# Second-layer v copied in one operation with a transfer for its other half, and refitted orders on all engines

## The chip, the cores and the metric

The kernel runs on all 8 cores of one Trainium2 chip, one program per core on its own part of the data. The time is that of the slowest core, in microseconds (us) on the device. Engines are PE (TensorE), DVE (VectorE), ACT (ScalarE), POOL (GpSimd) and SP (SyncE, which here only issues transfers).

## What is computed

Two layers of the same kind, one along each axis of an image of 4 x 32 x 128 x 64. Each layer normalizes over the 32 channels, joins two neighbouring positions to 64 features, runs a gated linear attention with 4 heads of 32, and adds a transposed convolution of its output to its input.

```python
u = ln4d(x, gamma, beta)                     # over the channels
f = unfold(u)                                # two neighbours: 64 features
q, k, v, r = f @ Wq * Dk**-0.5, f @ Wk, f @ Wv, f @ Wr
gk = log_sigmoid(f @ Wg1 @ Wg2) / 32         # gate
gc = cumsum(gk)                              # within a chunk
o = masked((q * exp(gc)) @ (k * exp(-gc)).T) @ v   # and the state between chunks
o = o / sqrt(mean(o * o) + eps) * gn * (r * sigmoid(r))
y = deconv(o @ Wo) + x                       # then the same along the other axis
```

## The kernel before

Each core holds half an image. It makes the attention of a whole line by masked scores, with no state carried between chunks. The work is cut into **units** of 512 positions (`kh` in the code, 0 to 23) and **groups** (`g`, 0 to 15). Layer 1 has groups 0 to 7 with two units each (0 to 15). Layer 2 has groups 8 to 15 with one unit each (16 to 23): 8 to 11 are the *early* half of each line (units 16 to 19), 12 to 15 the *late* half (units 20 to 23). A late unit attends to its own positions and to those of its early partner.

For each unit: SP loads the features to the ring `F` (`load_group`); PE projects the gate (`project_z`), v, q and k; ACT, DVE and ACT again make the log-sigmoid (`gate_exp`, `cap_gate`, `gate_log`), DVE ends it (`max_gate`) and splits it in a high half (`split_gate_hi`), POOL in a low one (`split_gate_lo`); PE sums it along the line (`sum_gate`); ACT takes the exponentials (`decay_exp_q`, `decay_exp_k`), and DVE multiplies them in (`decay_q`, `decay_k`). In layer 1 SP then spreads q over the heads (`spread_q`). For each group: PE makes the scores (`scores0`, `scores_early`, `scores_late`), DVE masks them (`mask_scores`), PE multiplies with v (`attend0`, `attend_early`, `attend_late`); `square_o`, `mean_square`, `log_ms`, `factor_log` and `factor` make the norm and the silu of r, and POOL multiplies (`gated_out`, for the last group of a layer DVE: `last_out`). `head0(p)` on PE and `store(p)` on DVE give piece p of layer 1's output, on which the norm of layer 2 (`center`, `square_x`, `mean_x`, `var_x`, `log_x`, `exp_x`, `norm_x`, `split_hi`, `split_lo`) works. `keep_clock` is a matmul whose result nobody reads.

Each engine's work stands in an order written out by hand, a list of calls at the end of its block. Engines meet only through semaphores: each call first waits (`wait_ge`) for what it reads and for the buffer that it writes to be free. An engine runs its list in order, so a call that waits holds all behind it.

The v of layer 2 lies in eight buffers. `copy_v(kh)` on ACT copies the accumulator `pGV[:, 1]`. For an early unit b it writes the lower 64 rows of `v[2b]` and the upper 64 rows of `v[2b + 1]`, in two operations; `attend_early` reads those. For the late unit it writes the other two halves, in reversed line order, so that each buffer then holds one early and one late half for `attend_late`.

Of the kernel before, what the change touches and what calls it, by code (L numbers as in the profile page):

```python
# [17 lines left out]
ACT = mybir.ActivationFunctionType  # L18
# [6 lines left out]
H, DH = 4, 32  # L25
# [102 lines left out]
def build(nc, x, xres, const, layers, out):  # L128
    ctx = ExitStack()
    with ctx:  # L130
# [88 lines left out]
        qi_ready, ki_ready = sem("qi_ready"), sem("ki_ready")  # L219
        q_spread = [sem(f"q_spread{m}") for m in range(2)]  # L220
# [84 lines left out]
        def _(sp):  # L305
# [63 lines left out]
            load_group(1); load_group(2); spread_first(0); load_group(3); spread_first(1); spread_q(1); load_group(4)  # L369
            load_group(5); spread_q(2); load_group(6); spread_q(3)  # L370
            sp.wait_ge(k_done, 8)
            load_group(7); spread_q(4); spread_q(5); spread_q(6); spread_q(7); load_group(8); load_group(9)
            load_group(10); load_group(11); load_group(12); load_group(13); load_group(14); load_group(15)
            store_late(0); store_early(); store_late(1); store_late(2); store_late(3)
# [3 lines left out]
        def _(pool):  # L378
# [22 lines left out]
            split_gate_lo(11); split_gate_lo(12); gated_out(2); gated_out(3); split_gate_lo(13); split_gate_lo(14)  # L401
            split_gate_lo(15); gated_out(4); gated_out(5); gated_out(6); split_gate_lo(17); split_gate_lo(18)
            split_gate_lo(19); split_gate_lo(20); gated_out(8); split_gate_lo(21); gated_out(9); split_gate_lo(22)
# [3 lines left out]
        def _(act):  # L407
# [140 lines left out]
            log_x(0); exp_x(0); log_x(1); exp_x(1); split_hi(0); copy_hi(0); split_hi(1); copy_hi(1); gate_exp(0)  # L548
            square_x(2); gate_log(0); copy_v(0); log_x(2); gate_exp(1); exp_x(2); gate_log(1); decay_exp_q(0)
            decay_exp_k(0); copy_v(1); gate_exp(2); square_x(3); gate_log(2); decay_exp_q(1); decay_exp_k(1); copy_v(2)  # L550
            gate_exp(3); log_x(3); gate_log(3); split_hi(2); exp_x(3); decay_exp_q(2); gate_exp(4); decay_exp_k(2)
# [683 lines left out]
```

## Time and profile before

| what | us |
|---|---|
| median of 3 runs | 174.32 (173.35 to 174.48) |
| the profiled execution | 173.46 |
| its span on the slowest core (core 6), first to last instruction | 171.6 |
| spans of the other cores | 169.2 to 171.5 |
| PE, DVE, ACT, POOL busy in the span | 152.0, 146.1, 138.8, 47.6 |

Matmuls are pipelined and their records overlap, so PE's busy time is a little more than the time in which it makes progress; DVE's and ACT's records overlap their neighbours by up to 0.1 us as well. The idle time of an engine is given in the profile together with what ended it.

### The profile page before, as it was taken

Reading aid. Unit: us, or ns where it says so; the run is one execution under the profiler, and the core shown is the slowest. Engines: PE = TensorE matmul, PEld = TensorE weight load, DVE = VectorE, ACT = ScalarE, POOL = GpSimd, SP = SyncE. Lnnn points to the kernel's source line nnn. Section 1 sums busy time; section 2 is a strip of 40 time slices with the busy share of each in tenths; the row PEclk is TensorE's granted clock in tenths of the full one; section 3 lists DMA queues with packets and bytes.
Section 4 is the critical chain, followed back from the end, with each engine's and each line's share of the span. In section 5 each row is a group of like instructions: output and inputs, shape, how many; then the busy total and the mean of one; then the engine's idle time right before and its main releaser. Section 6 shows DMA issues by size and latency. Waiting matters only on the chain. (4 is left out here: it accounts for less than half of the span.)

```text
span 171.6 us, 8127 instructions; the slowest of 8 cores (169.2 to 171.6 us)
## 1 busy us (share of the span) xinstructions
PE 152.0 (89%) x3414; PEld 106.1 (62%) x3414; DVE 146.1 (85%) x259; ACT 138.8 (81%) x267; POOL 47.6 (28%) x46
## 2 busy tenths in 40 slices
PE   0988888789889989999999786998999999899991
PEld 0656666668567768766664654765667675685551
DVE  5259997999999989999997759999999799785682
ACT  2199897999799969978699289999969899859770
POOL 6000023323435233452432200222054031220530
PEclk9999999999999999999999999999999999999999
DMA  4952524123544330200202123002120200000021
GB/s 110 240 152 113 96 52 79 29 61 53 92 91 81 60 71 5 53 14 19 52 0 65 34 42 53 2 8 31 27 34 4 34 4 4 6 6 4 4 80 50
DMA packets 27429, 8.64 MB, mean 50 GB/s; under 512 B 24512, under 2 KB 25504, under 8 KB 27392
## 3 DMA queue, kind: packets, MB, share of 16 engines
q1 hardware_dynamic: 26800, 7.41, 20.8%
q8 instruction: 27, 0.44, 1.1%
q10 hardware_dynamic: 416, 0.35, 0.9%
q0 software_dynamic: 176, 0.35, 0.8%
q14 instruction: 10, 0.08, 0.2%
HBM read 2.63 MB, written 0.52 MB: 18 GB/s over the span
## 5 line engine op out<-in xcount | busy, mean ns | idle before, releaser
L387 POOL TENSOR_TENSOR gate_lo<-gate,gate_hi 128x512 f16<-128x512 f32 x22 | 27.0, 1229 | 88.8 <-DVE gate_hi L672 87.5
L397 POOL TENSOR_TENSOR og<-o_r,fac 128x512 f32<-128x512 f32 x14 | 18.1, 1291 | 28.8 <-ACT fac L532 12.0
L721 DVE TENSOR_TENSOR AT<-pAO,CONST 128x1024 f32<-128x1024 f32 x16 | 19.2, 1214 | 1.5 <-PE pAO L949 1.4
L665 DVE SCALAR_TENSOR_TENSOR gate<-pGV,gln 128x512 f32<-128x512 f32 x24 | 16.4, 684 | 1.4 <-ACT gln L465 1.1
L900 PE MATMUL pQK<-F,Whi 128*128 128x512 f16 (+1 forms) x48 | 16.6, 346 | 0.6 <-DVE ki L710 0.4
L465 ACT ACTIVATE gln<-gcap 128x512 f32<-128x512 f32 x24 | 15.2, 632 | 2.3 <-DVE gcap L658 2.2
L445 ACT ACTIVATE gexp<-pGV 128x512 f32<-128x512 f32 x24 | 14.3, 597 | 2.9 <-PE pGV L885 2.3
L901 PE MATMUL pQK<-F,Wlo 128*128 128x512 f16 (+1 forms) x48 | 16.3, 344 | 0.0
L728 DVE TENSOR_TENSOR AT<-pAO,CONST 128x1024 f32<-128x1024 f32 x12 | 14.6, 1219 | 1.6 <-PE pAO L1005 1.5
L884 PE MATMUL pGV<-Whi,F 128*128 128x128 f16 x96 | 13.3, 219 | 2.3 <-DVE gate L665 1.3
L482 ACT ACTIVATE ek<-pC 128x512 f32<-128x512 f32 x24 | 14.3, 595 | 0.0
L931 PE MATMUL pC<-tri,gate_hi 128*128 128x128 f16 x96 | 13.3, 220 | 1.0 <-POOL gate_lo L387 0.8
L1052 PE MATMUL pAO<-osq,ones 128*128 128x512 f32 x24 | 13.0, 623 | 0.7 <-DVE o_r L743 0.7
L894 PE MATMUL pGV<-Whi,F 128*128 128x128 f16 x96 | 13.4, 220 | 0.2 <-ACT v L455 0.2
L513 ACT ACTIVATE osq<-pAO 128x512 f32<-128x512 f32 x16 | 9.5, 595 | 5.0 <-PE pAO L1043 2.9
L895 PE MATMUL pGV<-Wlo,F 128*128 128x128 f16 x96 | 13.3, 219 | 0.0
L932 PE MATMUL pC<-tri,gate_lo 128*128 128x128 f16 x96 | 13.3, 219 | 0.0
L884 PEld LDWEIGHTS pGV<-Whi,F 128*128 128x128 f16 x96 | 9.1, 97 | 6.7 <-issue 4.2
L885 PE MATMUL pGV<-Wlo,F 128*128 128x128 f16 x96 | 13.3, 219 | 0.0
L696 DVE TENSOR_TENSOR QI<-pQK,eq 128x256 f32<-128x256 f32 (+1 forms) x24 | 12.1, 503 | 1.0 <-ACT eq L476 0.9
L658 DVE TENSOR_SCALAR gcap<-gexp 128x512 f32<-128x512 f32 x24 | 11.7, 487 | 1.2 <-ACT gexp L445 0.9
L502 ACT ACTIVATE rln<-ecap 128x512 f32<-128x512 f32 x16 | 10.0, 628 | 3.1 <-DVE ecap L736 3.1
(163 smaller groups left out, 406.4 us busy)
## 6 DMA issues: line engine op xcount, KB each, us to landing
Qbd<-QI SPq DMA_DIRECT2D x28, 64.0 KB, 2.0
X<-in_x SPq DMA_DIRECT2D x4, 260.0 KB, 6.6
F<-U0hi SPq DMA_DIRECT2D x14, 64.0 KB, 2.5
F<-U0lo SPq DMA_DIRECT2D x14, 64.0 KB, 2.6
XRES<-in_xres SPq DMA_DIRECT2D x1, 512.0 KB, 3.5
F<-U SPq DMA_DIRECT2D x16, 32.0 KB, 2.0
F<-UL SPq DMA_DIRECT2D x12, 32.0 KB, 2.2
CONST<-in_const SPq DMA_DIRECT2D x1, 336.0 KB, 7.6
```

The lines of the kernel that those rows point to most:

```text
L387: nc.gpsimd.tensor_tensor(gate_lo[kh % 2][:], gate[kh % 2][:], gate_hi[kh % 2][:], ALU.subtract).then_inc(gate_lo_ready, 1)
L397: nc.gpsimd.tensor_tensor(og[:, g % PG, :], o_r[g % 2][:], fac[:], ALU.mult).then_inc(og_ready, 1)
L445: nc.scalar.activation(gexp[kh % 2][:], pGV[:, 0], ACT.Exp, scale=-1.0 / UW).then_inc(gexp_ready, 1)
L465: nc.scalar.activation(gln[kh % 2][:], gcap[kh % 2][:], ACT.Ln, bias=1.0).then_inc(gln_ready, 1)
L482: nc.scalar.activation(ek[kh % 2][:], pC[:], ACT.Exp, scale=-1.0).then_inc(ek_ready, 1)
L665: nc.vector.scalar_tensor_tensor(gate[kh % 2][:], pGV[:, 0], -1.0 / UW, gln[kh % 2][:], ALU.mult, ALU.max).then_inc(gate_ready, 1)
L721: nc.vector.tensor_tensor(to[:].rearrange("p (a w q) -> p a w q", w=2, q=OWN), pA[:, x, :].rearrange("p (a q) -> p a q", q=OWN).unsqueeze( ...
L728: nc.vector.tensor_tensor(to[:].rearrange("p (a t) -> p a t", t=w), pA.rearrange("p x (j t) -> p (x j) t", t=w), mask.unsqueeze(1).broadca ...
L884: nc.tensor.matmul(pGV[:, 0, j], tok, Whi[n][:, 0, :], start=True, stop=False)
L894: nc.tensor.matmul(pGV[:, 1, j], tok, Whi[n][:, 1, :], start=True, stop=False)
L900: nc.tensor.matmul(to, Whi[n][:, m, :], moving, start=True, stop=False)
L901: return nc.tensor.matmul(to, Wlo[n][:, m, :], moving, start=False, stop=True)
```

## The change

1. `copy_v` of an early unit is one operation that writes all 128 rows of `v[2b]`, and `attend_early` reads both halves from there. A new step on SP, `keep_v(b)`, waits for this copy and copies the upper 64 rows to `v[2b + 1]`. The late copies, still two operations, now wait for that transfer and for the early group's attention, since they write over what both read.
2. The lists of all five engines are in a new order; some `keep_clock` calls move, and there are three matmuls more of them (18 against 15).
3. On PE a call takes `seen="..."`, the names of semaphores for which it does not wait, as an earlier wait implies them.

```diff
+            def keep_v(b):
+                sp.wait_ge(v_ready, KH0 + 2 * (b + 1))
+                sp.dma_start(v[2 * b + 1][HALF:2 * HALF], v[2 * b][HALF:2 * HALF]).then_inc(v_saved, DMA)
...
@@ SP's list, second layer
-            load_group(10); load_group(11); load_group(12); load_group(13); load_group(14); load_group(15)
-            store_late(0); store_early(); store_late(1); store_late(2); store_late(3)
+            spread_q(7); load_group(8); load_group(9); load_group(10); load_group(11); keep_v(0); load_group(12)
+            keep_v(1); load_group(13); keep_v(2); load_group(14)
+            sp.wait_ge(v_done, 20)
+            load_group(15); keep_v(3); store_early(); store_late(0); store_late(1); store_late(2); store_late(3)
...
@@ copy_v, the second layer's part
-                    act.wait_ge(att_done, KH0 - NV + 2 * b + 2)
+                    if not late:
+                        act.wait_ge(att_done, KH0 - NV + 2 * b + 2)
+                        nc.scalar.activation(v[2 * b][:], pGV[:, 1], ACT.Copy, scale=1.0 / UW).then_inc(v_ready, 2)
+                        return
+                    act.wait_ge(att_done, KH0 + b + 1)
+                    act.wait_ge(v_saved, (b + 1) * DMA)
                     for w in range(2):
                         rows = slice(w * HALF, w * HALF + HALF)
-                        to = v[2 * b + (w ^ late)][rows]
-                        nc.scalar.activation(to[:, ::-1, :] if late else to, pGV[rows, 1], ACT.Copy, scale=1.0 / UW).then_inc(v_ready, 1)
+                        nc.scalar.activation(v[2 * b + 1 - w][rows][:, ::-1, :], pGV[rows, 1], ACT.Copy, scale=1.0 / UW).then_inc(v_ready, 1)
...
@@ one of PE's calls, as all of them now
-            def project_z(kh):
+            def project_z(kh, *, seen=""):
...
                 if kh > 0:
-                    pe.wait_ge(gate_ready, kh)
+                    if "gate_ready" not in seen:
+                        pe.wait_ge(gate_ready, kh)
...
@@ PE's list, the first units
-            mean_x(3); project_z(2); project_v(2); project_q(1); sum_gate(1, 0); var_x(3); project_z(3); project_k(1)
-            project_q(2)
-            pe.wait_ge(xln_ready, 4)
-            keep_clock(2, pA[:, 0]); scores0(0, 0); project_k(2); sum_gate(2, 0); project_z(4); keep_clock(2, pO)
+            mean_x(3); project_z(2); keep_clock(1, pA[:, 0]); project_q(1); project_v(2); keep_clock(3, pA[:, 0])
+            sum_gate(1, 0); project_z(3, seen="f_loaded"); project_k(1); sum_gate(2, 0); var_x(3); project_z(4)
...
@@ PE's list, the change of layers
-            head0(1); scores0(7, 0); scores0(7, 1)
             pe.wait_ge(y_ready, 2)
-            mean_x(5); head0(2)
+            mean_x(5)
+            pe.wait_ge(ki_ready, DMA)
+            keep_clock(2, pO); head0(2); scores0(7, 1, seen="ki_ready q_spread")
             pe.wait_ge(y_ready, 3)
-            keep_clock(2, pO); mean_x(6); var_x(5); var_x(6)
+            mean_x(6); var_x(5); var_x(6)
...
-            sum_gate(16, 8); head0(3); project_k(16); project_z(18)
+            project_z(17); project_k(16, seen="ki_ready"); project_v(17)
+            pe.wait_ge(msln_ready, 8)
+            sum_gate(16, 8, seen="ek_ready r_raw_ready"); head0(3)
+            pe.wait_ge(f_loaded[2], 12 * DMA)
+            project_v(18); project_z(18, seen="f_loaded")
```

Three places of the new order, as the instructions stand in the built programs.

DVE near the end of layer 1, before: the lower part of layer 2's weights (`Wlo1`) comes ahead of the key product of unit 12 (`ki0`), with the store of piece 0 (`Y`) behind.

```order
L672 CAST gate_hi0<-gate0 128x512
L604 SCALAR_TENSOR_TENSOR Wlo1<-Wraw1,Whi1 128x640
L710 TENSOR_TENSOR ki0<-pQK,ek0 128x512
L665 SCALAR_TENSOR_TENSOR gate1<-pGV,gln1 128x512
L776 SCALAR_TENSOR_TENSOR Y<-pAO,cols0,XRES 128x64x8
L743 TENSOR_TENSOR o_r1<-pAO,r_raw1 128x512
```

Now the same operation stands behind the key product of unit 14 (`ki2`).

```order
L706 TENSOR_TENSOR QI1<-pQK,eq1 128x256
L720 TENSOR_TENSOR ki2<-pQK,ek0 128x512
L614 SCALAR_TENSOR_TENSOR Wlo1<-Wraw1,Whi1 128x640
L753 TENSOR_TENSOR o_r0<-pAO,r_raw0 128x512
L654 SCALAR_TENSOR_TENSOR xn0<-xc0,gb1,xrs0 128x512
```

It moved behind the store of piece 0, fourteen rows later in the list.

ACT in layer 2, before: the two operations that copy v of unit 18 (`v4`, `v5`) come behind r of group 9 and ahead of the mean-square log of group 8 (`msln`).

```order
L488 ACTIVATE er<-pC 128x512
L494 ACTIVATE r_raw1<-pC 128x512
L455 ACTIVATE v4<-pGV 64x512
L455 ACTIVATE v5<-pGV 64x512
L521 ACTIVATE msln<-pAO,eps 128x512
```

Now one operation, behind the exponential of unit 21 (`gexp1`) and the log of group 9.

```order
L498 ACTIVATE er<-pC 128x512
L451 ACTIVATE gexp1<-pGV 128x512
L504 ACTIVATE r_raw0<-pC 128x512
L531 ACTIVATE msln<-pAO,eps 128x512
L459 ACTIVATE v4<-pGV 128x512
L475 ACTIVATE gln1<-gcap1 128x512
```

It moved twelve calls later.

SP now, in the same stretch: the transfer that waits for this copy (`v5<-v4`) stands ahead of the four loads of group 14 (`F2`).

```order
L335 DMA F1<-UL 32x8x64 x3
L358 DMA v5<-v4 64x512 [waits v_ready]
L335 DMA F2<-UL 32x8x64 [waits r_done]
L335 DMA F2<-UL 32x8x64 x3
L335 DMA F3<-UL 32x8x64 [waits r_done,v_done]
```

Before, the loads of groups 12 to 15 stood in SP's queue with nothing between them.

## Rows read from the trace of the kernel before

**Rows 1.** The page, busy us, share of the span and instructions.

```profile
PE 152.0 (89%) x3414; PEld 106.1 (62%) x3414; DVE 146.1 (85%) x259; ACT 138.8 (81%) x267; POOL 47.6 (28%) x46
```

**Rows 2.** Busy time by stretch: length, then PE, PEld, DVE, ACT, POOL; clock, DMA.

```profile
12.00:40.00 28.00, 24.42 (x353) 18.86 (x352) 26.18 (x55) 25.82 (x49) 6.37 (x5) 1.00 0.33 70
40.00:80.00 40.00, 37.98 (x862) 27.43 (x865) 38.94 (x71) 35.64 (x72) 14.65 (x13) 1.00 0.29 55
80.00:107.00 27.00, 23.61 (x486) 15.46 (x478) 22.31 (x37) 20.41 (x42) 6.83 (x5) 1.00 0.21 41
107.00:153.00 46.00, 44.22 (x1249) 30.93 (x1250) 42.24 (x71) 39.75 (x79) 13.15 (x11) 1.00 0.09 15
153.00:171.60 18.60, 14.34 (x450) 8.49 (x448) 11.20 (x18) 12.02 (x22) 3.84 (x3) 1.00 0.10 32
```

**Rows 3.** The copies of v: two groups of instructions, one pair in time.

```profile
L459 ACT ACTIVATE v<-pGV 128x512 f32<-128x512 f32 x16 | 9.6, 598 | 0.4 <-PE pGV L895 0.4
L455 ACT ACTIVATE v<-pGV 64x512 f32<-64x512 f32 x16 | 9.4, 587 | 0.2
103.35 1.19 ACT L455 ACTIVATE v<-pGV 64x512 f32<-64x512 f32 x2
```

**Rows 4.** In order of time, start and duration in us: unit 2's decay.

```profile
26.57 1.45 POOL L387 TENSOR_TENSOR gate_lo<-gate,gate_hi 128x512 f16<-128x512 f32 x1 [3.08 <-DVE gate_hi L672]
27.18 0.71 PE L848 MATMUL pAO<-ones 128*128 128x128 f32 x4 [0.58 <-ACT xln L419]
28.89 0.22 PE L931 MATMUL pC<-tri,gate_hi 128*128 128x128 f16 x1
29.54 0.38 ACT L476 ACTIVATE eq<-pC 128x256 f32<-128x256 f32 x1 [0.73 <-PE pC L932]
29.95 0.42 DVE L696 TENSOR_TENSOR QI<-pQK,eq 128x256 f32<-128x256 f32 x1 [0.88 <-ACT eq L476]
```

**Rows 5.** DVE in order of time, the end of layer 1.

```profile
80.23 0.82 DVE L604 SCALAR_TENSOR_TENSOR Wlo<-Wraw,Whi 128x640 f16<-128x640 f32 x1
...
82.17 1.11 DVE L776 SCALAR_TENSOR_TENSOR Y<-pAO,cols,XRES 128x512 f32<-128x512 f32 x1
...
91.15 0.69 DVE L710 TENSOR_TENSOR ki<-pQK,ek 128x512 f32<-128x512 f32 x1 [0.98 <-issue]
```

**Rows 6.** PE in order of time, the change of layers.

```profile
97.98 0.71 PE L848 MATMUL pAO<-ones 128*128 128x128 f32 x4 [0.90 <-DVE Y L776]
...
107.14 0.90 PE L1069 MATMUL pAO<-og,E 128*32 128x128 f32 x24 [1.08 <-DVE og L766]
107.97 0.39 PE L900 MATMUL pQK<-F,Whi 128*128 128x512 f16 x1
...
108.42 0.22 PE L884 MATMUL pGV<-Whi,F 128*128 128x128 f16 x1
```

**Rows 7.** Group 14's load: ACT and PE in time, SP's issues, time to landing.

```profile
126.23 0.60 ACT L445 ACTIVATE gexp<-pGV 128x512 f32<-128x512 f32 x1 [0.91 <-PE pGV L885]
...
131.73 0.22 PE L884 MATMUL pGV<-Whi,F 128*128 128x128 f16 x1
...
L334 SPq DMA_DIRECT2D F<-UL x16: 585/612/1356, 115.8 to 133.9; - x16
...
F<-UL SPq DMA_DIRECT2D x12, 32.0 KB, 2.2
```

**Rows 8.** PE in order of time, unit 12's gate projection and unit 10's gate sum.

```profile
60.87 0.22 PE L885 MATMUL pGV<-Wlo,F 128*128 128x128 f16 x1
60.92 0.22 PE L931 MATMUL pC<-tri,gate_hi 128*128 128x128 f16 x1
```

**Rows 9.** The chain that ended last: start us, us, what.

```profile
156.21 1.09 PE pAO L1005 x64
...
162.39 1.08 PE pAO L1043 x64
...
168.21 0.35 DVE ZB L786
```

More of the change, by code:

```diff
@@ L832, in _ @@
+            store(5); out_r(15); last_silu(15); last_out(15); store(6); store(7); store(8)
         @block.tensor
@@ L886, in project_z, with project_v @@
                 last.then_inc(z_done, 1)
-            def project_v(kh):
+            def project_v(kh, *, seen=""):
                 n = layer(group_of(kh))
                 if kh > 0:
-                    pe.wait_ge(v_ready, kh if kh < KH0 else 2 * kh - KH0)
+                    if "v_ready" not in seen:
+                        pe.wait_ge(v_ready, kh if kh < KH0 else 2 * kh - KH0)
                 for j in range(TILES):
@@ L925, in sum_gate @@
                 if kh > 0:
-                    pe.wait_ge(ek_ready, kh)
+                    if "ek_ready" not in seen:
+                        pe.wait_ge(ek_ready, kh)
                 if r_before > 0:
-                    pe.wait_ge(r_raw_ready, r_before)
+                    if "r_raw_ready" not in seen:
+                        pe.wait_ge(r_raw_ready, r_before)
                 for j in range(TILES):
@@ L940, in scores0 @@
                 else:
-                    pe.wait_ge(q_spread[g % 2], (g + 1) // 2 * (H * DMA))
-                pe.wait_ge(ki_ready, kh + 1)
+                    if "q_spread" not in seen:
+                        pe.wait_ge(q_spread[g % 2], (g + 1) // 2 * (H * DMA))
+                if "ki_ready" not in seen:
+                    pe.wait_ge(ki_ready, kh + 1)
                 if g > 0 and x == 0:
-                    pe.wait_ge(at_ready, 2 * g)
+                    if "at_ready" not in seen:
+                        pe.wait_ge(at_ready, 2 * g)
                 for line in range(2 * TILES):
@@ L995, in scores_late @@
                 if x == 0:
-                    pe.wait_ge(qi_ready, kh + 1)
-                    pe.wait_ge(ki_ready, kh + 1)
-                pe.wait_ge(at_ready, masks_before(g, x))
+                    if "qi_ready" not in seen:
+                        pe.wait_ge(qi_ready, kh + 1)
+                    if "ki_ready" not in seen:
+                        pe.wait_ge(ki_ready, kh + 1)
+                if "at_ready" not in seen:
+                    pe.wait_ge(at_ready, masks_before(g, x))
                 for j in range(TILES):
@@ L1045, in attend_late, with mean_square @@
                 o.then_inc(att_done, 1)
-            def mean_square(g):
-                pe.wait_ge(osq_ready, g + 1)
+            def mean_square(g, *, seen=""):
+                if "osq_ready" not in seen:
+                    pe.wait_ge(osq_ready, g + 1)
                 if not ends_layer(g):
-                    pe.wait_ge(o_r_ready, g + 1)
+                    if "o_r_ready" not in seen:
+                        pe.wait_ge(o_r_ready, g + 1)
                 nc.tensor.matmul(p_ms(g), ones32[:], osq[:], start=True, stop=True).then_inc(ms_done, 1)
@@ L1097, in head_late @@
                 else:
-                    pe.wait_ge(og_ready, logs_before(PIECES[p][-1]) + 1)
-                pe.wait_ge(edge_ready, 1)
+                    if "og_ready" not in seen:
+                        pe.wait_ge(og_ready, logs_before(PIECES[p][-1]) + 1)
+                if "edge_ready" not in seen:
+                    pe.wait_ge(edge_ready, 1)
                 for j in range(TILES):
@@ L1152, in _ @@
[L1152 to L1153 removed]
+            mean_x(6); var_x(5); var_x(6)
             pe.wait_ge(xln_ready, 7)
[L1155 removed]
+            keep_clock(1, pO); project_z(16, seen="gate_ready"); project_q(16, seen="qi_ready")
+            attend0(7, 0, seen="o_r_ready v_ready"); attend0(7, 1, seen="at_ready v_ready")
+            project_v(16, seen="v_ready"); mean_square(7)
```

346 lines of the change are left out of this document (200 added, 146 removed).

## The prediction

> **What bounds the kernel now.** I read the page's busy shares first, then the busy time by stretch, then single stalls in order of time. Over the span three engines are close together: PE 89%, DVE 85%, ACT 81% [rows 1]. By stretch the limit moves [rows 2]. From 12 to 40 us DVE has 26.18 of 28.00 us, and from 40 to 80 us 38.94 of 40.00: the first layer runs at DVE's pace. From 80 to 107 us, where the first layer ends and the second starts, every engine waits (DVE 22.31, PE 23.61, ACT 20.41 of 27.00): this is a chain of short steps. From 107 to 153 us PE has 44.22 of 46.00. Behind that, PE has 14.34 of 18.60 and the end is a chain again. The granted clock is 1.00 in all of them, so it is no term here. The profiled execution took 173.46 us with a span of 171.6 us; the median of the three timed runs is 174.32 us, 0.86 us more. I make the sum against 173.46 and move the result by 0.86.
>
> **The copy of v.** Now an early unit's v leaves the accumulator in two 64-row operations, 587 ns each on average, while a 128-row operation of the first layer takes 598 ns [rows 3]: half the rows cost the same. The pair of unit 16, at 103.35, takes 1.19 us; a single one would take 0.6. Four units give about 4 x 0.6 = 2.4 us of ACT. One of these four sits in the chain before 107 us; the others lie in the stretch that PE bounds, where ACT has 39.75 of 46.00 us [rows 2]. There a freed ACT only makes its readers' data ready sooner. I count 0.3 us for the direct effect, with 0 and 2.4 as ends.
>
> *A rule against this term.* PE is the busiest engine of the page [rows 1], and the copy's change frees ACT, the least busy of the three. The Trainium skill (Perfetto Trace Analysis, "Identifying the Most-Contended Engine") says to optimize the engine with the highest occupancy first, and warns that matmul busy time is a poor measure of PE's room. By that rule alone this term is 0 and the sum below 0.3 us less; the rows by stretch are why I keep it above 0.
>
> **The transfer that takes its place.** Four 64-row transfers enter SP's queue, each behind a wait for the copy. On ACT nothing new is queued that matters: the second writer of each pair (units 20 to 23) now waits for the transfer and for the early unit's attention, and both are done many us before. On SP the third one (unit 18) stands ahead of the F load of group 14. Before, that load went out from 123.40 on. In the new order unit 18's copy comes later than any other early one, three ACT operations behind the exponential of unit 21, directly after the mean-square log of group 9. That exponential starts at 126.23 [rows 7]; the four together are 2.3 us, and the key projection of unit 20, which stood ahead of them on PE, comes later now (0.4 less), so the copy ends near 128.1. Then SP issues the transfer (0.5, the size of its other issues) and four loads 0.6 us apart, and the last lands 2.2 us after its issue [rows 7]: 128.1 + 0.5 + 3 x 0.65 + 2.2 = 132.8. PE starts the gate projection that reads it at 131.73 now [rows 7], but in the new order one set of late scores (1.09 us, [rows 9]) comes before it: 132.8 too. The margin is nothing; I take 0 of stall, and up to 1.0 us in the range.
>
> **Layer 1, the start.** DVE's longest stall there is 0.88 us at 29.95: the product with the decay of unit 2 waits for ACT, which waits 0.73 us for PE's gate sum; that sum starts at 28.89, although its input was ready at 26.57 + 1.45 = 28.02, because PE stood at a keep-clock matmul that waited for a log, and then did scores and a projection [rows 4]. The new order puts the gate sum of unit 2 ahead of that wait. On DVE two operations of the second layer's set-up go from before unit 1's gate maximum to after unit 3's or far later. DVE has 1.82 us idle from 12 to 40 [rows 2]; I take back half, 0.9 us (0 to 1.4).
>
> **Layer 1, the rest.** From 40 to 80 us only 1.06 us of DVE is idle, so a new order can't give more than that, and can lose. What does help is work that leaves the stretch: the lower part of the second layer's weights (0.82 us at 80.23) now comes after the product of unit 14, next to the 0.98 us in which DVE idles before 91.15 [rows 5]. The last DVE operations of layer 1 come 0.7 us sooner, if nothing else is late. I take 0.7 (0 to 0.8).
>
> **The change of layers.** From 97 to 107 us the last heads of layer 1, the norm of its output and the first gates of layer 2 hang on each other. PE waits 0.90 us until 97.98 for the store of piece 2, and then does two keep-clock matmuls, half a microsecond, before the mean on which the chain hangs [rows 6]. In the new order these stand before the head of piece 2, and the second scores of group 7 fill the wait, so the mean starts 0.55 us sooner; one keep-clock matmul placed before the first gate projection takes 0.15 back. Behind it, ACT's pair for v (above) and the query projection move out of the way. I take 0.5 us (a loss of 0.3 to a gain of 0.9). Then PE waits 1.08 us until 107.14 for DVE's last product of layer 1, and right after the head does the key projection of unit 16, from 107.97 to 108.42 [rows 6]. The new order does that projection inside the wait: 0.4 us less work for PE ahead of 153, where PE is the limit (0 to 0.45).
>
> **The waits left out on PE.** By the built program PE's instructions name 413 waits before and 231 after. A satisfied wait costs nothing visible: the gate sum of unit 10, which waits on three semaphores, starts at 60.92, one matmul step (0.05 us) behind the last matmul of the gate projection before it [rows 8]. Only after a late release can an extra wait show. I take 0.2 us for it and for the regrouping of PE's order from 107 to 153, where 1.78 us of PE is idle (0 to 1.2).
>
> **The end.** From the attention of group 15 at 162.39 to the store at 168.21 the links are one behind the other [rows 9], and both orders have the same links. I take 0.
>
> **The sum.** 0.3 + 0.9 + 0.7 + 0.5 + 0.4 + 0.2 = 3.0 us gained. Against it I set 0.7 us for stalls that the new order makes and the rows can't show (two of the size of the one at 29.95 would be 1.8, none would be 0; three PE keep-clock matmuls are added). That is 2.3 us: 173.46 - 2.3 = 171.2 for the profiled execution, and **172.0 us** as a median, 1.3% faster. Within 1% of 174.32 (172.6 to 176.1) is what a measurement of this kernel can't tell from no change.
>
> **Rivals.**
> 1. *The saturated engine holds.* DVE keeps its pace through layer 1 and PE through 107 to 153: moving work inside a full stretch gives nothing, and only what leaves one counts, the weights and the key projection. Then 0.7 + 0.4 - 0.3 = 0.8 us: 173.5. For it: 1.06 us of idle DVE in 40 us. Against it: the stalls of rows 4 and 6 are not in full stretches. Chance 0.27.
> 2. *SP's queue makes it slower.* The copy of unit 18 is later than I placed it, and with it the load of group 14, since SP works in order. The gate projection of unit 22 waits, and every late unit behind it. It decides when the copy ends later than about 128.1 us on the old scale. If it ends 3 us later, for instance because the log ahead of it waits for PE, the whole 3 us falls on PE, which is full there. Less the 2.3 gained, 0.7 slower: 175.0; with the layer-1 gains missing too, 176. Chance 0.11.
> 3. *The order fits better than I can see.* Every stall named above goes (1.4 + 0.8 + 0.9 + 0.45) and PE gets 1.2 of its idle time back, against no new stalls: 4.8 us: 169.5. For it: DVE's idle time of 1.82 us from 12 to 40 and 4.69 from 80 to 107 [rows 2]. Chance 0.17.
> 4. *The change doesn't do what it says* (late v still written by halves from the accumulator, a copy gained and a transfer paid for nothing): the late units keep their pairs, which is so in the new order too, but the early ones are single operations there. Chance 0, as the order shows.
>
> My forecast has 0.45. The range from 169.8 to 174.8 leaves out most of rival 2 and the far half of rival 3. Faster by over 1%: eight tenths of my forecast and all of rival 3, 0.53. Slower by over 1%, above 176.1: the far part of rival 2, 0.08. Within 1%: the rest, 0.39.
>
> **What the profile after would show.** 64-row copies x8 instead of x16 and 128-row x20 instead of x16. DVE's stall at 29.95 gone; the store of piece 0, which starts at 82.17 [rows 5], 1 to 1.6 us sooner. The head of piece 3 on PE (107.14 now) near 105.0, and the wait ahead of it down to about 0.6. The gate projection of unit 22 without a DMA wait; if its releaser is the F load, rival 2 holds. I am wrong if layer 1 ends no sooner, or if the stretch behind 107 us is longer than now.

## The result

The changed kernel is slower: 175.28 us (174.62 to 178.62, 12 runs) against 174.62 us (173.35 to 177.45, 12 runs) on the same chip. The ratio is 1.0073, 95% interval 1.004 to 1.0106: 0.7% slower where 1.3% faster was predicted, and outside the predicted range. Disturbed runs are left out of the ratios here and below, so a ratio can differ from the quotient of the medians. The profiled execution took 175.27 us with a span of 173.5 us on core 1, 1.8 us more than before, where the sum had 2.3 us less.

The page after, engines over the span, to be set beside [rows 1]:

```profile
PE 154.5 (89%) x3420; PEld 108.1 (62%) x3420; DVE 149.5 (86%) x259; ACT 136.0 (78%) x263; POOL 48.6 (28%) x46
```

ACT does 2.8 us less, as the copy of v promises. DVE is busy 3.4 us longer with the same 259 instructions. Core 1's granted clock was 0.94 from 12 to 40 us (1.00 in [rows 2]), so the rows below are of core 6 (span 172.6 us), the core that [rows 2] show. Its stretches, with the same columns:

```profile
12.00:40.00 28.00, 24.32 (x345) 18.52 (x344) 26.54 (x54) 25.84 (x50) 6.47 (x5) 1.00 0.33 68
40.00:80.00 40.00, 37.85 (x877) 28.02 (x878) 38.93 (x68) 35.22 (x72) 15.23 (x14) 1.00 0.30 56
80.00:107.00 27.00, 25.26 (x486) 15.26 (x478) 23.83 (x41) 20.26 (x43) 6.53 (x5) 1.00 0.20 40
107.00:153.00 46.00, 44.28 (x1255) 31.04 (x1256) 41.60 (x70) 39.27 (x77) 14.04 (x11) 1.00 0.15 27
153.00:172.60 19.60, 14.51 (x446) 8.91 (x445) 12.61 (x18) 10.43 (x19) 3.83 (x3) 0.99 0.10 31
```

The stretches show no hole. From 40 to 80 us DVE is as busy as before, 38.93 us, but with 68 operations instead of 71. The place of the loss shows in the start of one and the same operation in both traces, as the median of the eight cores (us, one profiled execution each):

| DVE operation | before | after | later by |
|---|---|---|---|
| first norm, `norm_x(0)` | 10.56 | 11.21 | 0.65 |
| `max_gate` of unit 6 | 39.34 | 38.83 | -0.51 |
| `max_gate` of unit 14 | 73.12 | 74.93 | 1.81 |
| `store(0)`, end of layer 1 | 80.92 | 81.57 | 0.65 |
| `max_gate` of unit 17 | 105.58 | 106.65 | 1.07 |
| `max_gate` of unit 22 | 134.34 | 135.83 | 1.49 |
| `out_r` of group 14 | 160.00 | 159.98 | -0.02 |
| last store | 166.80 | 167.91 | 1.11 |

Between two rows the two kernels do not always do the same work, since the lists changed. The maximum of unit 6 comes 0.51 us sooner, with less work ahead of it: `decay_k(3)` and `prepare_sums(1)` stand behind it now, `decay_q(4)` ahead. And the last row but one isn't a gain: the second mask of group 15 stood ahead of `out_r(14)` before and stands behind it now (core 6, before and after).

```profile
159.57 1.22 DVE L728 TENSOR_TENSOR AT<-pAO,CONST 128x1024 f32<-128x1024 f32 x1
160.65 1.21 DVE L738 TENSOR_TENSOR AT<-pAO,CONST 128x1024 f32<-128x1024 f32 x1
```

From unit 22's maximum to the last store, the same work in both apart from neighbours, the change gains 0.4 us.

The copies of v are as announced, 20 operations of 128 rows and 8 of 64:

```profile
L469 ACT ACTIVATE v<-pGV 128x512 f32<-128x512 f32 x16 | 9.8, 611 | 0.1
L465 ACT ACTIVATE v<-pGV 64x512 f32<-64x512 f32 x8 | 4.7, 589 | 0.6 <-PE pGV L910 0.5
L459 ACT ACTIVATE v<-pGV 128x512 f32<-128x512 f32 x4 | 2.4, 596 | 0.0
```

The start, DVE of core 6 in order of time. The cast of `tri` and the copy of `Wraw`, which waits 1.92 us for PE, now stand ahead of the first norm (11.57); before, on this core, that norm started at 10.66.

```profile
9.14 0.23 DVE L621 CAST tri<-CONST 128x128 f16<-128x128 f32 x1
...
11.37 0.29 DVE L603 COPY Wraw<-pC 128x128 f32<-128x128 f32 x1 [1.92 <-PE pC L847]
11.57 0.75 DVE L654 SCALAR_TENSOR_TENSOR xn<-xc,gb,xrs 128x520 f32<-128x520 f32 x1
```

Unit 2, PE and DVE of core 6, to [rows 4]: PE's gate sum starts at 27.74 instead of 28.89, and the 0.88 us stall is gone. All of DVE's idle time from 12 to 40 us fell by less than that stall, from 1.82 to 1.46 us.

```profile
27.74 0.22 PE L951 MATMUL pC<-tri,gate_hi 128*128 128x128 f16 x1 [0.30 <-ACT ek L492]
28.39 0.38 ACT L486 ACTIVATE eq<-pC 128x256 f32<-128x256 f32 x1
```

SP of core 6, groups of issues in order of time. Before, the load of group 6 (`F<-U0hi`, `F<-U0lo`) goes out at 48.24.

```profile
44.87 3.33 SPq L352 DMA_DIRECT2D Qbd<-QI  x4
48.24 1.30 SPq L334 DMA_DIRECT2D F<-U0hi  x2
49.59 1.32 SPq L334 DMA_DIRECT2D F<-U0lo  x2
51.01 3.56 SPq L352 DMA_DIRECT2D Qbd<-QI  x4
```

After, the spreads of groups 2 and 3 (eight issues) stand ahead of it: 55.09. At the other place, the transfer of v stands ahead of the loads of groups 14 and 15.

```profile
46.59 8.46 SPq L353 DMA_DIRECT2D Qbd<-QI  x8
55.09 1.31 SPq L335 DMA_DIRECT2D F<-U0hi  x2
...
127.88 0.51 SPq L358 DMA_DIRECT2D v<-v  x1
128.44 5.85 SPq L335 DMA_DIRECT2D F<-UL  x8
```

PE of core 6 waits for both loads, at the gate projections of units 12 and 22; before, no core did at either place (the last line is core 0).

```profile
61.10 0.23 PE L898 MATMUL pGV<-Whi,F 128*128 128x128 f16 x1 [0.35 <-DMA F<-U0lo]
132.95 0.23 PE L898 MATMUL pGV<-Whi,F 128*128 128x128 f16 x1 [0.16 <-DMA F<-UL]
133.05 0.23 PE L898 MATMUL pGV<-Whi,F 128*128 128x128 f16 x1 [0.63 <-DMA F<-UL]
```

The change of layers, core 6, to [rows 6]. Before, the store of piece 2 was followed by the two keep-clock matmuls at 97.98 and only then by its mean, and the first gate exponential of layer 2 (`gexp` of unit 16) started at 101.25.

```profile
98.53 0.39 PE L852 MATMUL pGV<-Y,ones 128*128 128x128 f32 x2
101.25 0.60 ACT L445 ACTIVATE gexp<-pGV 128x512 f32<-128x512 f32 x1 [0.29 <-PE pGV L885]
```

Now the order puts a wait for the last key product (L720) and the keep-clock matmuls ahead of `head0(2)`. The store of piece 2 waits 0.85 us for that head, and its mean comes at 98.12, 0.41 us sooner. One keep-clock call, ahead of the gate projection and behind a wait for the norm's log, takes it back: 0.33 us from 100.27 to the projection at 100.60, and the exponential starts at 101.25 as before. The wait ahead of the head of piece 3 is 0.56 instead of 1.08 us, but the head starts at 107.14 as before.

```profile
96.01 0.71 PE L858 MATMUL pAO<-ones 128*128 128x128 f32 x4 [0.17 <-DVE ki L720]
96.66 0.90 PE L1111 MATMUL pQK<-og,E 128*32 128x128 f32 x24
97.62 0.44 DVE L786 SCALAR_TENSOR_TENSOR Y<-pQK,cols,XRES 128x128 f32<-128x128 f32 x1 [0.85 <-PE pQK L1111]
98.12 0.49 PE L862 MATMUL pGV<-Y,ones 128*128 128x128 f32 x2
100.27 0.49 PE L858 MATMUL pAO<-ones 128*128 128x128 f32 x2 [0.46 <-ACT xln L425]
101.25 0.60 ACT L451 ACTIVATE gexp<-pGV 128x512 f32<-128x512 f32 x1 [0.51 <-PE pGV L899]
107.14 0.90 PE L1111 MATMUL pAO<-og,E 128*32 128x128 f32 x24 [0.56 <-DVE og L776]
```

### The profile page after: what moved, and what is told of

Its sections match the earlier page's. It is cut to its first block, busy times and chain, and to the rows that moved or that the text cites. A ratio compares the mean times of both kernels' runs of the same rounds, so it can differ in the third digit from the quotient of the medians.

```text
span 173.5 us, 8068 instructions; the slowest of 8 cores (170.1 to 173.5 us)
## 1 busy us (share of the span) xinstructions
PE 154.5 (89%) x3420; PEld 108.1 (62%) x3420; DVE 149.5 (86%) x259; ACT 136.0 (78%) x263; POOL 48.6 (28%) x46
## 4 chain that ended last, share of the span: by engine, by line
PE 48%; issue 20%; DVE 11%; ACT 10%; DMA 3%; SPq 3%; POOL 2%; DVEq 0%; ACTq 0%; POOLq 0%
PE pAO L1094 4%; PE pAO L994 3%; PE pAO L1038 3%; PE pQK L915 3%; PE pGV L898 3%; PE pAO L1083 3%; SPq L335 2%; PE pAO L972 2%; PE pQK L916 2%; PE pAO L1111 2%; PE pGV L899 2%; DVE gcap L668 2%; PE pGV L909 2%; PE pC L951 2%; DVE gate L675 2%
## 5 line engine op out<-in xcount | busy, mean ns | idle before, releaser
L403 POOL TENSOR_TENSOR og<-o_r,fac 128x512 f32<-128x512 f32 x14 | 19.0, 1360 | 35.7 <-ACT fac L542 21.8
L668 DVE TENSOR_SCALAR gcap<-gexp 128x512 f32<-128x512 f32 x24 | 13.1, 544 | 3.3 <-ACT gexp L451 2.9
L486 ACT ACTIVATE eq<-pC 128x256 f32<-128x256 f32 (+1 forms) x24 | 11.0, 458 | 3.8 <-PE pC L952 3.7
L762 DVE SCALAR_TENSOR_TENSOR fac_ln<-rln,msln 128x512 f32<-128x512 f32 x14 | 11.4, 815 | 2.5 <-ACT msln L531 2.5
```

The costliest lines, as they stand in the source:

```text
L403: nc.gpsimd.tensor_tensor(og[:, g % PG, :], o_r[g % 2][:], fac[:], ALU.mult).then_inc(og_ready, 1)
L668: nc.vector.tensor_scalar(gcap[kh % 2][:], gexp[kh % 2][:], EXP_CAP, None, ALU.min).then_inc(gcap_ready, 1)
```

## The experiments

All ratios are to the kernel before on the same chip, with the 95% interval. The kernels ran in six series (the first; e1 to e4; e5 to e8; e9 to e12; e13 to e16; e17 and e18), each on one chip, whose medians of the kernel before lay between 173.98 and 175.91 us. So two edits are compared by ratios, and directly only inside one series. One and the same kernel, e13 and e17, came out at 0.9935 and 0.9985: a difference of 0.5% between two series is no evidence by itself.

| kernel | median us | ratio | interval |
|---|---|---|---|
| changed kernel, first series | 175.28 | 1.0073 | 1.0040 to 1.0106 |
| e1 v alone, old orders | 175.98 | 0.9990 | 0.9940 to 1.0039 |
| e2 orders alone, old v | 177.68 | 1.0105 | 1.0047 to 1.0162 |
| e3 start back | 177.59 | 1.0077 | 1.0031 to 1.0122 |
| e4 waits back | 179.46 | 1.0215 | 1.0154 to 1.0276 |
| e5 changed kernel again | 178.04 | 1.0051 | 1.0019 to 1.0083 |
| e6 group 6 first | 177.15 | 1.0024 | 0.9975 to 1.0073 |
| e7 POOL overlap | 179.49 | 1.0124 | 1.0082 to 1.0166 |
| e8 transfer behind | 176.37 | 1.0000 | 0.9956 to 1.0044 |
| e9 waits out, old orders | 175.14 | 1.0049 | 1.0016 to 1.0081 |
| e10 v and waits out, old orders | 175.29 | 1.0072 | 1.0043 to 1.0101 |
| e11 layer 1 as before | 174.79 | 1.0026 | 1.0000 to 1.0052 |
| e12 only layer 1 as after | 177.42 | 1.0198 | 1.0170 to 1.0226 |
| e13 e11 and transfer behind | 175.30 | 0.9935 | 0.9890 to 0.9981 |
| e14 changed, both swaps | 176.39 | 1.0032 | 0.9994 to 1.0069 |
| e15 e9 padded | 176.74 | 1.0008 | 0.9969 to 1.0046 |
| e16 e13 with the old end | 175.90 | 1.0011 | 0.9977 to 1.0045 |
| e17 e13 again | 173.98 | 0.9985 | 0.9955 to 1.0015 |
| e18 e13 with old v | 175.21 | 1.0075 | 1.0044 to 1.0106 |

### The single copy of v: e1, e2, e18

e1 puts change 1 into the old orders, e2 takes it out of the changed kernel, e18 out of a better order (below).

```diff
@@ SP's list in e1, orders of before
-            load_group(11); load_group(12); load_group(13); load_group(14); load_group(15)
+            load_group(11); keep_v(0); load_group(12); keep_v(1); load_group(13); keep_v(2)
+            load_group(14); load_group(15); keep_v(3)
```

> The kernel before, every order kept, with the new copy of v alone: one 128-row copy for an early unit, and the transfer of its upper half in SP's list, each ahead of the load of the next group (12, 13, 14; the fourth at the end). If the orders cost the 0.7% and the copy of v is harmless (my theory), this runs 0.3 us faster than before (174.3 against 174.6, at most 2.4 us faster). If the transfer in SP's in-order list costs the time (rival), this is 0.5 to 2 us slower than before, and the gate projection of unit 22 waits for the F load.

> The changed kernel with v copied as before: two 64-row operations for an early unit, no transfers, all new orders and left-out waits kept. If the orders carry the loss (my theory), this is as slow as the changed kernel, 175.3, or 0.3 to 1 us slower still, since ACT does four copies more. If the transfers carry it (rival), it is back at 174.3 or below.

> The same version with v copied as before, in two operations, with no transfer, everything else equal: the worth of term one (0.3 us booked, 0 to 2.4), on the same chip. In the old order the new copy made no difference (0.999). In the changed kernel taking it back cost 0.3 to 0.5% (1.0105 against 1.0073 and 1.0051, other chips). If the new order needs it: 0.3 to 0.6% slower than its neighbour, with the wait behind ACT's pair for unit 16 near 104 us and those of units 17 to 19 behind it. If not: equal.

In the old orders the copy is worth nothing that can be measured (0.9990), and no core of e1 waits for a load at unit 22 or 23. e2 is at 1.0105, so the orders and the left-out waits are slow without the new copy too. Its cores wait 0.80 to 1.53 us for the load at unit 12 and 0.41 to 1.20 at unit 23, with no transfer of v in SP's queue. In the orders of e17 the copy does count: e18 is at 1.0075 and e17, its neighbour on the same chip that differs in change 1 alone, at 0.9985, 0.9% by the ratios and 1.2 us by the medians. ACT of core 6 in e18 shows how; the second pair, unit 17's, stands directly ahead of the decay exponential `eq` of unit 16:

```profile
106.71 0.39 ACT L427 ACTIVATE UL<-xn,gb 128x128 f16<-128x128 f32 x1
107.00 1.19 ACT L452 ACTIVATE v<-pGV 64x512 f32<-64x512 f32 x2
108.21 0.60 ACT L473 ACTIVATE eq<-pC 128x512 f32<-128x512 f32 x1
```

and in e17:

```profile
105.77 0.39 ACT L434 ACTIVATE UL<-xn,gb 128x128 f16<-128x128 f32 x1
106.06 0.58 ACT L457 ACTIVATE v<-pGV 128x512 f32<-128x512 f32 x1
106.53 0.59 ACT L484 ACTIVATE eq<-pC 128x512 f32<-128x512 f32 x1
```

From the gate maximum of unit 16 to that of unit 18 (medians of the cores) e18 takes 8.90 us, e17 7.83: two of the four pairs lie on the chain, 0.5 us each. e2 and the changed kernel differ there by as much (8.90 and 7.82); before and e1 do not (7.90 and 7.89).

### SP's queue: e8, e6, e14

```diff
@@ e8; e14 has both
-            keep_v(1); load_group(13); keep_v(2); load_group(14)
+            keep_v(1); load_group(13); load_group(14); keep_v(2)
@@ e6
-            load_group(5); spread_q(2); spread_q(3); load_group(6); load_group(7);
+            load_group(5); spread_q(2); load_group(6); spread_q(3); load_group(7);
```

> The changed kernel once more, unedited, as the measure for the three beside it on the same chip. Every theory: 0.7% slower than before, within 0.4 to 1.1%.

> The changed kernel with one swap in SP's list: the transfer of unit 18's v stands behind the load of group 14, no longer ahead of it. In the changed kernel the copy of v of unit 18 lies at 126.9 to 128.0, the transfer's issue right behind it, the load's four issues behind that, and the gate projection of unit 22 waits 0.3 to 0.6 us for the load. Theory of the transfer in SP's queue: that wait goes and the kernel is 0.3 to 0.6 us faster than the changed one. Rival (PE has other waits behind it that take the place): within 0.2 us.

> The changed kernel, with one swap in SP's list: the load of group 6 stands ahead of the spread of group 3 again. In the new order SP waits there for the product of unit 7 and issues the load from 54.8 us on, before it did from 47.0; PE's gate projection of unit 12 then waits 0.2 to 1.3 us for that load, depending on core and run. Theory of SP's queue: this wait goes, DVE's gate maximum of unit 12 comes 0 to 0.9 us sooner, the kernel is 0.3 to 0.8 us faster than the changed one. Theory that DVE sets the pace of layer 1: the wait is cover for nothing, same as the changed kernel.

> The changed kernel with both swaps in SP's list: group 6's load ahead of the spread of group 3, and group 14's load ahead of the transfer. If the two queue costs add (0.3% and 0.5%), 0.997 to 0.999 of before, 0.8% below the changed kernel. If idle PE without a releaser near 61 us takes the place of the first, as the one swap alone showed on 6 of 8 cores, no better than the transfer swap alone, 1.000.

PE's wait for the F load, us per core (cores 0 to 7), from the profiled execution of each:

```
                at unit 12 (group 6)                      at units 22, 23 (groups 14, 15)
changed         0.21 0    0.32 0    0.24 0.23 0.35 0.22   0.63 0.57 0.20 0.44 0.40 0.31 0.16 0.31
e5 (again)      0.90 0.53 1.00 1.19 1.01 0.45 0.28 0.25   0.55 2.34 0.57 0.99 0.32 0.64 0.19 0.71
e6              0    0    0    0    0    0    0    0      0.73 0.44 1.29 0.67 1.70 0.68 1.80 0.38
e8              0.20 0    0.78 1.09 0.81 1.32 0.22 0.24   0    0    0    0    0.60 0.96 0    0
before          0    0    0    0    0    0    0    0      0    0    0    0    0    0    0    0
```

In the profiled execution of e5 core 1, with the 2.34, had a granted clock of 0.978. Both waits are made by the order of SP's list, and each swap takes its own away; two cores of e8 wait at unit 23 instead. e8's center is 0.5% below its neighbour e5 (the intervals overlap), the size expected. In the traces the wait is worth less: from unit 17's maximum to unit 22's it is 28.76 us before, 29.05 in the changed kernel and 28.74 in e8. e6 is 0.3% below e5, about 0.5 us, which the intervals don't resolve. From unit 6's maximum to unit 12's it takes 25.9 us, as the changed kernel does (25.8; before 24.9): taking the load's wait away did not shorten the stretch. On six of its cores something else stands at the same place (0.17 to 1.43 us; core 3, PE):

```profile
63.32 0.22 PE L898 MATMUL pGV<-Whi,F 128*128 128x128 f16 x1 [1.43 <-issue]
```

PE idles there for nothing that the profile names. e14 shows the same on six cores (0.35 to 1.43 us) and is no better than e8: the two queue costs don't add.

### The start: e3

```diff
-            center(0); center(1); prepare_sums(0); prepare_norm(0); copy_gate_weight(0, pC); norm_x(0); weights_hi(0)
+            center(0); center(1); prepare_norm(0); norm_x(0); copy_gate_weight(0, pC); weights_hi(0)
...
-            copy_lo(1); cap_gate(0)
+            copy_lo(1); cap_gate(0); prepare_sums(0)
```

> The changed kernel with three DVE operations of the start where they stood before: the cast of the triangular matrix behind the first gate's cap, and the copy of the multiplied gate weight behind the first norm. My theory says that in the new order the first norm stands behind these two, which wait for a transfer and for PE: norm of piece 0 starts 0.6 us sooner, back near 10.6, and the whole kernel is 0.6 us faster than the changed one, 174.7. A rival says that the first 10 us only shift slack, since DVE's rate over 12 to 80 us sets the end of layer 1: then 175.3 as the changed kernel.

The norm comes at 10.81 instead of 11.21, but the maximum of unit 6 at 38.91, where the changed kernel has 38.83. The kernel is at 1.0077; its interval alone would not exclude the 0.6 us, the trace shows them lost by unit 6. My theory of the start fell: a sooner first norm gains nothing there.

### DVE beside POOL: e7

Most of DVE's extra 3.4 us lies in a few single operations. Core 6 of the changed kernel:

```profile
67.33 1.16 POOL L393 TENSOR_TENSOR gate_lo<-gate,gate_hi 128x512 f16<-128x512 f32 x1 [1.74 <-DVE gate_hi L682]
67.56 1.21 DVE L668 TENSOR_SCALAR gcap<-gexp 128x512 f32<-128x512 f32 x1 [0.31 <-ACT gexp L451]
...
127.18 1.28 POOL L393 TENSOR_TENSOR gate_lo<-gate,gate_hi 128x512 f16<-128x512 f32 x1 [1.53 <-DVE gate_hi L682]
127.40 1.60 DVE L762 SCALAR_TENSOR_TENSOR fac_ln<-rln,msln 128x512 f32<-128x512 f32 x1
```

Elsewhere these take 0.42 and 0.68 us; here each ends 0.3 or 0.5 us behind POOL's. The 48 gate maxima and 32 `out_r` that start beside POOL on the eight cores read an accumulator, and none takes longer than its usual 0.69 us. The Trainium skill (SBUF — State Buffer, "SBUF: two separate sides") says that the port pair which DVE and POOL share is an exclusive lock, held for the whole instruction by whichever starts first: a POOL operation, or a DVE operation in a 2-port mode or with two SBUF inputs. The trace agrees: POOL started 0.2 us ahead at both places, and DVE ended behind it.

```diff
-            split_gate_hi(12); cap_gate(13); decay_k(10); decay_q(11); max_gate(13); out_r(3);
+            split_gate_hi(12); decay_k(10); decay_q(11); cap_gate(13); out_r(3); max_gate(13);
@@ and factor_log(4), (9), (14) behind the neighbour that follows
```

> The changed kernel with four pairs of neighbours swapped in DVE's list, nothing else. In the new order four DVE operations whose operands all lie in SBUF start while a POOL operation runs, and last until about 0.3 to 0.55 us behind its end: the gate cap of unit 13 1.21 to 1.4 us instead of 0.43, the factor logs of groups 4, 9 and 14 0.95, 1.60 and 1.36 instead of 0.68. The swaps let a DVE operation that reads the accumulators run there first. Theory of the shared resource: the four take 0.43 and 0.68 again, 2.7 us of DVE in all, and the kernel is 0.8 to 2 us faster than the changed one. Rival (the operations are long for their own sake, or DVE's time is slack there): they keep their length, or the kernel's time stays within 0.3 us.

The operations shrink, the kernel doesn't. Core 6 of e7:

```profile
67.06 1.16 POOL L393 TENSOR_TENSOR gate_lo<-gate,gate_hi 128x512 f16<-128x512 f32 x1 [1.65 <-DVE gate_hi L682]
67.60 0.69 DVE L720 TENSOR_TENSOR ki<-pQK,ek 128x512 f32<-128x512 f32 x1 [0.62 <-issue]
68.54 0.42 DVE L668 TENSOR_SCALAR gcap<-gexp 128x512 f32<-128x512 f32 x1
...
167.77 0.24 PE L1146 MATMUL pGV<-ogE,E 128*32 128x2 f32 x8 [0.70 <-POOL og L403]
```

The gate maxima of units 12 and 14 are 10.58 us apart instead of 10.31, since the cap on the gate's chain now starts later, and the factor log of group 14, put behind a store, makes PE wait 0.70 us for POOL at the end. e7 is at 1.0124, slower than the changed kernel (e5, in the same series, 1.0051). The stretched time was real, but from unit 12 to unit 14 DVE now idles 1.0 us where it idled 0.3: the shorter operation only made room for a wait.

### The waits on PE: e4, e9, e15

```diff
@@ e4, at each such place; e9 is the reverse in the old orders (164 waits)
-                    if "gate_ready" not in seen:
+                    if True:
@@ e15, e9 with this at PE's start
+            for _ in range(71):
+                pe.wait_ge(ones_ready, 5)
```

> The changed kernel with every wait on PE restored, orders kept. I had booked part of 0.2 us for them. If a satisfied wait costs nothing: the same as the changed kernel within 0.1 us. If each of the 182 waits costs PE even 10 ns in the stretch that PE bounds (some 60 of them), 0.6 us slower. If the left-out waits were a loss, faster; nothing in the traces speaks for that.

> The kernel before, its orders and its copy of v kept, with only the waits on PE left out that an earlier wait implies (164 of them, worked out for the old order). The prediction had them at nothing. Restoring 175 waits in the changed kernel made the median core span 2.0 us longer (175.0 against 173.0, though on two chips) and put 0.6 to 2 us of idle PE with no releaser at 61 us. If the waits cost that by themselves, this is 1 to 2 us faster than before. If that idle time hung on where PE's instructions lay just there, this is within 0.3 us of before.

> The kernel before with the implied waits left out (1.0049), and 71 satisfied waits put at PE's start, where it waits for the input anyway, so that the instructions behind lie about where they lay before. Leaving the waits out took 71 semaphore instructions from PE and brought 0.3 to 0.8 us of idle PE with no releaser at 153 us, on all cores. If that idle time hangs on where the instructions lie in PE's program (code is brought in pieces of 16 KB, 27 of them), it goes, and the time is 1.000 of before. If the left-out waits cost for another reason, it stays at 1.005.

Putting the waits back into the changed kernel costs 1.4 to 1.6%, by far more than either size looked for. All cores then idle at one place with no releaser, 0.60 to 1.97 us (core 6 of e4), and three of them wait another 1.4 us for an F load at 102 to 104 us.

```profile
62.71 0.23 PE L910 MATMUL pGV<-Wlo,F 128*128 128x128 f16 x1 [1.97 <-issue]
```

Yet the reverse edit in the old orders, waits out, is 0.5% *slower* than before. Its loss stands at two places. One is such idle time in a set of scores, 0.26 to 0.81 us on seven cores (core 6 of e9). The other is ahead of the first scores of group 7, where PE waits for the last spread of q: 0.50 to 1.24 us on all cores, before 0 to 0.52.

```profile
153.50 0.57 PE L1026 MATMUL pAO<-QI,KX 32*64 32x64 f32 x21 [0.81 <-issue]
```

e15 doesn't settle why, since its pad is only half of what was left out: the pages count 8127 instructions before, 8064 in e9 and 8099 in e15, so 71 waits became 35 instructions, and those behind do not lie where they lay. Its ratio is back at 1.0008 and the wait for q at 0 to 0.48 us, but the idle time at 153 us is still there on six cores (0.26 to 0.48). e1, with every wait in place, has it as well, on three cores (0.32 to 0.35). And the pad itself costs: the first matmul of core 2 starts at 5.51 with no releaser, in e9 at 3.66 when its input arrives.

```profile
5.51 0.77 PE L851 MATMUL pAO<-X,ones 128*128 128x260 f32 x1 [5.51 <-issue]
```

e9, first matmul:

```profile
3.66 1.21 PE L851 MATMUL pAO<-X,ones 128*128 128x260 f32 x2 [3.66 <-DMA X<-in_x]
```

That part is clear: 71 satisfied waits cost PE's front end at least 1.85 us, at least 26 ns each. That they cost nothing in [rows 8] was true while PE had matmuls queued.

The idle places with no releaser can be traced further. PE's program arrives in pieces of 16 KB, transfers of their own (the page counts 27 on its queue q8, `instruction`). The twenty profiled executions have 68 places behind 15 us where PE idles 0.25 us or more with no releaser, and at every one PE starts again 1.2 to 1.6 us after such a piece has ended. Of its 1969 waits of that length with a named releaser, 249 (13%) end so. So PE waits there for its program, as far as timing can show it. What makes a piece late at one place in one kernel and not in another is not shown.

### Which order: e10 to e13, e16, e17

Each list is cut at the store of piece 0 (81 us). e10 has old order in both parts, e11 old then new, e12 new then old, the changed kernel new in both; all four have the new copy and implied waits left out. Two operations that the new order moves behind that store, `weights_lo(1)` and `factor_log(4)`, 1.5 us of DVE together, stand ahead of it in e10, e11 and e12, as before.

```diff
@@ e13: e11, and on SP
-            keep_v(1); load_group(13); keep_v(2); load_group(14)
+            keep_v(1); load_group(13); load_group(14); keep_v(2)
@@ e16: e13, and from attend_late(13) on the lists of before
```

> The same with the new copy of v and its transfers as well, all orders still those of before. Since the copy of v alone made no difference (0.999), this runs as the one with the waits left out alone. If the new order is what loses, this beats the changed kernel by 0.7% or more and is the corner of a square: old or new order in layer 1, old or new order behind it.

> New copy of v, implied waits left out, every engine's list as before up to the store of piece 0 (81 us), and from there as in the changed kernel. In the traces the changed kernel reaches that store 0.65 us later than before, and loses 0.4 us more behind it. Theory that layer 1's order (SP's spread of group 3 ahead of the load of group 6, the start) carries most: 0.6 us faster than the changed kernel, so 0.4 us slower than before (1.002). Rival that the order behind it carries the loss: as slow as the changed kernel (1.005 to 1.007).

> The other corner: lists of the changed kernel up to the store of piece 0, and of before from there, with the new copy of v and implied waits left out. Theory that layer 1's order carries most of the loss: 1.004 against before. Rival: 1.000 to 1.001.

> Layer 1 in the order of before, the rest as in the changed kernel, and the transfer of unit 18's v behind the load of group 14. If the two costs found add up (transfer ahead of the load 0.5%, layer 1's order 0.4%), this is 0.997 to 0.999 of before, where the one with layer 1 alone had 1.0026. If the wait for group 14's load was cover for another, it stays at 1.0026.

> As the first of these four, and from the attention of group 13 on (about 152 us) the lists of before as well. In the trace the changed kernel needs 7.9 us from its product of group 14 to its last store, before 6.8, though it reaches that product at the same time; the prediction had the end at nothing. If the end's order costs this 1.1 us: 0.992 to 0.994 of before. If the point where one enters the end only shifted, since PE has the same work left: within 0.2% of the first of these four.

> The version that came out ahead of both kernels (0.9935, 95% 0.989 to 0.998: layer 1's lists of before, the rest of the changed kernel, group 14's load ahead of the transfer), once more, unedited. Median core spans had said no difference to before (172.0 and 172.0). If it is ahead: 0.990 to 0.997 again. If the first ratio was luck: 0.999 to 1.001.

e11 came out where expected, 1.0026, against 1.0051 and 1.0073 for the changed kernel in other series; the intervals overlap. The traces say more clearly what layer 1's new order costs. From unit 6's maximum to the store of piece 0, the ten kernels with its old order take 40.7 to 41.5 us (median of the cores), the nine with the new one 42.7 to 44.0. Behind the cut the new order is the better one, 1.0026 against 1.0072 on one chip. e12 at 1.0198 is the surprise. Its first store comes at 83.0 us instead of 81.6, and this is the 1.5 us of the two operations that stand ahead of the store again.

e10 is worth a second look. It has none of the new orders and is as far from the kernel before as the changed kernel is, 1.0072. So the loss of 0.7% is not simply that of the orders: waits left out cost 0.5% in the old ones (e9), layer 1's order costs more, the order behind the cut gains, and e4 shows that the parts don't add.

With the transfer moved too (e13, e17) the loss is gone, 0.9935 and 0.9985; the second interval holds 1, so a version that surely beats the kernel before was not found. It does beat the changed kernel, and e14, which differs from it in layer 1 alone, in the same series (1.0032 against 0.9935). The old end (e16) is worse than the new one in the same series, 1.0011 against 0.9935.

## Why the prediction was wrong, step by step

- **Copy of v**, 0.3: mechanism right, size off. It is 0 in the old orders and 1.2 to 1.6 us in those of e17, inside the ends 0 and 2.4: two of the four copies lie on the chain there, not one. The rule from the Trainium skill (Perfetto Trace Analysis, "Identifying the Most-Contended Engine"), to look at the busiest engine first, would have had it at 0. So it was in the old orders (e1); e18 against e17 says otherwise, since ACT was the least busy of the three and on the chain.
- **The transfer**, 0 with up to 1.0: the wait is there on all cores, 0.16 to 0.63 us; it is worth 0.3 us in the traces and 0.5% in e8's ratio. "The margin is nothing" was right; a margin of nothing should have been booked as half the range. This is rival 2's mechanism at a fifth of its size or less. That the time fell where rival 2 put it, 175 to 176, is chance: most of it has other reasons.
- **Layer 1, the start**, 0.9: the stall named is gone, but the term was mis-sized. DVE's idle time fell by 0.36 us from 12 to 40 us. From the first norm to the maximum of unit 6 the changed kernel gains 1.16 us, and 0.8 of them are DVE work that moved out of that interval, part of it ahead of the norm, which comes 0.65 us later.
- **Layer 1, the rest**, 0.7: the step that failed. From unit 6's maximum to the store of piece 0 the change loses 1.16 us. That work which leaves the stretch lets the store come sooner was right: e12, which keeps the weights and a factor log ahead of it, has the store 1.4 us later. What failed is "if nothing else is late", booked at nothing in this term. From the first norm to that store DVE does four operations fewer, 2 us of work, and is busy 68.0 us instead of 68.6: operations stretched beside POOL are 1.9 us longer in sum than alone, before 0.5. The cap of unit 13 is one of them, and between the maxima of units 12 and 14 the change loses 1.42 us. e7 shows that shortening it alone gains nothing, e6 that the late load of group 6 isn't the cause alone, although I had looked at SP's queue in layer 2 only. The rest is not tied to one operation and stays open.
- **Change of layers**, 0.5 + 0.4: failed too. From the store of piece 0 to unit 17's maximum 0.4 us were lost (0.65 late at the store, 1.07 at unit 17). The wait before the last head shrank as predicted and the projection moved into it. The mean came 0.41 us sooner on core 6, but the keep-clock call behind it took 0.33, not 0.15. Over all cores the mean came no sooner, as the store of piece 2 waited for `head0(2)`. Whether the order is the cause is not shown: e9 and e10, with the old order and the waits left out, lose 0.2 and 0.3 us at the same place.
- **Waits and regrouping**, 0.2: not a number at all. Waits put back cost 1.4% in the new order, waits left out cost 0.5% in the old one. That a satisfied wait costs nothing holds only behind queued matmuls.
- **The end**, 0: it stands. The 1.1 us between the last two rows of the table are the mask that moved. e16, made to win them back, was slower.
- **New stalls**, 0.7: too small; the sum was otherwise all gains.
- **What the profile after would show**: the copies, the stall of unit 2 and the wait of 0.6 us came as written. The store of piece 0 came 0.26 us sooner on core 6, not 1 to 1.6, and 0.65 later over all cores. The head of piece 3 stayed at 107.14, not 105.0. The gate projection of unit 22 did wait for the F load. "Wrong if layer 1 ends no sooner" was met.

## What to carry to other kernels

When all lists of a tuned kernel are reordered at once, a stall that goes in one place says little about the total: compare where the same operation starts in both traces, check that the same work lies ahead of it, and cut the change by stretch. Read each in-order queue, SP's above all, for every load against every wait that it was moved behind. An engine's long operation is not a cost until shortening it shows one.

## What the runs showed of the hardware

- DVE operations on SBUF alone stretch beside a POOL operation: 0.42 to 1.21 us, 0.68 to 1.60; in the kernel before too (a cap of 1.29 us at 45.17, POOL from 45.03 to 46.19).
- Waits on PE are instructions: leaving the implied ones out of the changed kernel took 71 instructions from the program (8139 recorded in e4, 8068 without). 71 satisfied waits in a row became 35 instructions and take at least 1.85 us.
- PE idled up to 1.97 us with no releaser, mostly at 60 to 63 us in e4, e6, e14 and on one core before, mostly at 152 to 158 us in e1, e9, e10, e12 and e15. At all 68 such places it started again 1.2 to 1.6 us after a 16 KB piece of its program had arrived.
